# A causal step in the contraction rows, and triangles cleared on GpSimd, in place of the mask products

**Profile.** How to read it: one execution, slowest core, us unless ns; L and a number is a source line. 1 busy time by engine, 2 the same in 40 slices (tenths; PEclk the granted TensorE clock), 3 DMA queues, 4 the chain that set the end, 5 groups by cost and what they waited for, 6 DMA issues and landing times. The chain is left out here.

```text
span 1798.0 us, 27979 instructions
## 1 busy us (share of the span) xinstructions
PE 1684.9 (94%) x9970; PEld 1020.1 (57%) x9971; DVE 1041.0 (58%) x2452; ACT 774.4 (43%) x1575; POOL 675.3 (38%) x643
## 2 busy tenths in 40 slices
PE   5999999679999999999999999999999999799898
PEld 4777777434445455555555555544544533578686
DVE  5433332467687676767666676766767610534366
ACT  2222222115454565655555555555555565411110
POOL 4500000005673453553453544454345255223350
PEclk9999999759999999999999999999999999899899
DMA  6655554663705504603702801900900500455596
GB/s 220 215 184 180 188 196 154 163 99 75 118 8 106 87 13 83 109 13 70 123 13 46 146 14 26 166 8 11 188 8 7 200 7 7 146 165 163 185 394 228
DMA packets 96927, 203.59 MB, mean 113 GB/s; under 512 B 10908, under 2 KB 28348, under 8 KB 91164
## 3 DMA queue, kind: packets, MB, share of 16 engines
q1 hardware_dynamic: 87592, 178.56, 38.5%
q0 software_dynamic: 9216, 23.47, 4.2%
HBM read 122.46 MB, written 79.01 MB: 112 GB/s over the span
## 5 line engine op out<-in xcount | busy, mean ns | idle before, releaser
L1035 ACT ACTIVATE probs_sb<-score_ps 128x512 f32<-128x512 f32 (+3 forms) x1280 | 608.8, 545 | 484.2 <-PE score_ps L1099 186.4
L919 POOL TENSOR_TENSOR pair_sum<-probs_sb 128x512 f32<-128x512 f32 x384 | 480.4, 1283 | 449.7 <-ACT probs_sb L1035 350.7
L942 DVE TENSOR_REDUCE part_max<-max_ps 128x1 f32<-128x512 f32 x768 | 473.4, 679 | 264.1 <-PE max_ps L1064 263.8
L1064 PE MATMUL max_ps<-k_aug,q_aug 104*128 104x512 f32 (+3 forms) x1280 | 536.3, 428 | 27.2 <-DMA q_aug<-q_rows_d 21.7
L1096 PE MATMUL score_ps<-q_aug,k_aug 106*128 106x512 f32 (+3 forms) x1280 | 493.8, 393 | 23.7 <-ACT probs_sb L1035 13.6
L1096 PEld LDWEIGHTS score_ps<-q_aug,k_aug 106*128 106x128 f32 x1280 | 245.3, 192 | 175.5 <-issue 110.7
L1064 PEld LDWEIGHTS max_ps<-k_aug,q_aug 104*128 104x128 f32 x1280 | 252.3, 198 | 134.1 <-DVE part_max L942 75.3
L1141 PE MATMUL acc_ps<-probs_sb,v_sb 128*32 128x512 f32 (+3 forms) x2560 | 296.4, 542 | 0.0
L938 DVE CUSTOM_DVE_ANT_0 max_ps<-max_ps,mask_row 128x384 f32<-128x384 f32 (+3 forms) x512 | 238.2, 515 | 65.9 <-PE max_ps L1064 64.3
L1141 PEld LDWEIGHTS acc_ps<-probs_sb,v_sb 128*32 128x32 f32 x2560 | 73.5, 111 | 120.9 <-issue 98.3
L613 DVE SCALAR_TENSOR_TENSOR st_lo<-group_ps,st_hi 128x512 fp32r<-128x512 f32 x64 | 44.2, 691 | 139.3 <-ACT st_hi L660 139.2
(11 more groups left out here) (175 smaller groups left out, 1735.9 us busy)
## 6 DMA issues: line engine op xcount, KB each, us to landing
k_aug<-k_hi_d SPq DMA_DIRECT2D x14, 1024.0 KB
q_aug<-q_hi_d SPq DMA_DIRECT2D x14, 1024.0 KB
slot_y_d<-y_rows SPq DMA_DIRECT2D x39, 256.0 KB, 2.1
xn_d<-xn SPq DMA_DIRECT2D x8, 1024.0 KB, 5.5
q_hi_d<-st_hi SPq DMA_DIRECT2D x32, 256.0 KB, 3.5
q_lo_d<-st_lo SPq DMA_DIRECT2D x32, 256.0 KB, 3.7
k_hi_d<-st_hi SPq DMA_DIRECT2D x32, 256.0 KB, 2.5
k_lo_d<-st_lo SPq DMA_DIRECT2D x32, 256.0 KB, 2.8
```

The lines of the kernel that those rows point to most:

```text
L919: nc.gpsimd.tensor_tensor(pair_sum[:, p % 2, hh], probs[:, s0, hh], probs[:, s1, hh], ALU.add).then_inc(pair_added, 1)
L942: nc.vector.tensor_reduce(part_max[:, hh * QT + i, kc:kc + 1], max_ps[:, bank, 0:w], AX.X, ALU.max).then_inc(max_taken, 1)
L1035: nc.scalar.activation(probs[:, r % P_SLOTS, hh, off:CH], score_ps[:, (r * HG + hh) % S_BANKS, off:CH], ACT.Exp).then_inc(exp_done, 1)
L1064: nc.tensor.matmul(max_ps[:, bank, 0:w], q_aug[0:ROW_MAX, half, hh, i * P:(i + 1) * P], k_aug[0:ROW_MAX, half, hh, kc * CH:kc * CH + w], s ...
```

**Timings so far.**

- median of 3 runs (lowest to highest): 1805.18 us (1797.81 to 1812.32)
- the profiled execution: 1799.71 us, span 1798.0 us, mean granted clock 0.967
- TensorE (PE) busy: 1684.9 us, 94%
- VectorE (DVE) busy: 1041.0 us, 58%
- ScalarE (ACT) busy: 774.4 us, 43%
- GpSimd (POOL) busy: 675.3 us, 38%
- score products, L1096: x1280, 493.8 us, mean 393 ns
- mask products, L1099: x512, 118.9 us, mean 232 ns
- maxima's products, L1064: x1280, 536.3 us, mean 428 ns
- VectorE's maxima, L942: x768, mean 679 ns
- GpSimd's pair sums, L919: x384, 480.4 us, mean 1283 ns

**Computes.**

```python
# x: (2, 2048, 512), 16 heads of 32, attention in fp32 with ALiBi and a causal mask
xn = _layernorm(x)
qkv = jnp.einsum('bsd,de->bse', xn, W_qkv)
q, k, v = heads(qkv)
attn = jnp.einsum('bhqd,bhkd->bhqk', q, k) / math.sqrt(32)
attn = attn + alibi_bias(seq_len, 16)[None] + causal_mask(seq_len)[None, None]   # -inf where key > query
attn = softmax(attn, axis=-1)
y = jnp.einsum('bhqk,bhkd->bhqd', attn, v)
attn_out = y.reshape(x.shape) @ W_o
# a top-1 mixture of 8 experts (512 x 512) works on the same xn
out = x + attn_out + ffn(xn)
```

**Modification.** The mask product after each diagonal score product goes, with its two constant tiles. The diagonal rounds' score products contract over 122 rows in place of 106. The 16 added rows are held in both tiles: on the query side row s is one where the query lies in the s-th block of 32 of its chunk, on the key side it is -2^100 for keys from the next block of 32 on. So a score is masked whenever its key lies in a later block of 32 than its query. Within a block of 32 the triangle stays, and one GpSimd instruction per diagonal round (four heads, 128 by 128 each) sets it to zero in the probabilities, after the exponential. TensorE's row sums and value products of that round wait for this instruction. The rows are built once, stored to DRAM, and loaded with two more transfers beside each load of the first two groups.

The diff, with the declarations of the tiles and the building of the rows cut:

```diff
@@ -44,6 +44,10 @@
 ROW_MAX = ROW_ALIBI + 2 * QC
 ROWS = ROW_MAX + 2
 AUG_ROWS = ROWS - ROW_ALIBI
+SUB = DH
+STEPS = CH // SUB
+DIAG_ROWS = ROWS + STEPS
+MASKED = -2.0 ** 100
 
 
 
...
@@ -151,8 +157,9 @@
 INVERT_AT = {(LAST_ROUND[c] + 2 + k) % NR: ((LAST_ROUND[c] + 2 + k) // NR, c, k)
              for c in range(QC) for k in range(INVERT_STEPS)}
 
-Y_BEFORE_PAIR = {min([p for p in range(NPAIR) if PAIR_LAST[p] > (LAST_ROUND[c] + 2 + INVERT_STEPS) % NR] or [NPAIR]):
-                 ((LAST_ROUND[c] + 2 + INVERT_STEPS) // NR, c) for c in range(QC)}
+SUMMED_OR_CLEARED = sorted([*PAIR_LAST.values(), *DIAG_OF])
+Y_BEFORE_ROUND = {min(r for r in SUMMED_OR_CLEARED if r > (LAST_ROUND[c] + 2 + INVERT_STEPS) % NR):
+                  ((LAST_ROUND[c] + 2 + INVERT_STEPS) // NR, c) for c in range(QC)}
 
 
 class Memory:
...
@@ -409,6 +415,18 @@
                 nc.gpsimd.memset(one_f[:], 1.0).then_inc(filled, 1)
                 nc.gpsimd.memset(zero_f[:], 0.0).then_inc(filled, 1)
 
+                nc.gpsimd.memset(steps[:, 0], 1.0).then_inc(step_made, 1)
+                nc.gpsimd.memset(steps[:, 1], 0.0).then_inc(step_made, 1)
+                pool.wait_ge(step_made, 2)
+
+                nc.gpsimd.affine_select(out=steps[:, 0], in_=steps[:, 0], compare_op=ALU.is_ge, fill=0.0, base=0,
+                                        pattern=[[1, CH]], channel_multiplier=-SUB).then_inc(step_made, 1)
+                nc.gpsimd.affine_select(out=steps[:, 1], in_=steps[:, 1], compare_op=ALU.is_ge, fill=MASKED, base=SUB - 1,
+                                        pattern=[[-1, CH]], channel_multiplier=SUB).then_inc(step_made, 1)
+                pool.wait_ge(step_made, 4)
+                nc.gpsimd.affine_select(out=steps[:, 0], in_=steps[:, 0], compare_op=ALU.is_ge, fill=0.0, base=SUB - 1,
+                                        pattern=[[-1, CH]], channel_multiplier=SUB).then_inc(step_made, 1)
+
                 nc.gpsimd.memset(tri[:], 1.0).then_inc(made, 1)
                 nc.gpsimd.memset(ones_bf[:], 1.0).then_inc(made, 1)
                 nc.gpsimd.iota(rank_i[:], [[-1, E]], base=E, channel_multiplier=0).then_inc(made, 1)
...
@@ -431,6 +449,8 @@
                 pool.wait_ge(group_done, 1)
                 pool.wait_ge(filled, 2)
                 q_row, k_row = (t.rearrange("r h (s n) -> r (h s) n", n=KEYS) for t in (m.q_rows_d, m.k_rows_d))
+                pool.wait_ge(step_made, 5)
+                pool.dma_start(m.steps_d.rearrange("t r n -> r t n"), steps[:]).then_inc(rows_stored, 16)
                 for r in (2 * QC, 2 * QC + 1):
                     pool.dma_start(k_row[r], one_f[:, 0:KEYS]).then_inc(rows_stored, 16)
                     pool.dma_start(q_row[r], zero_f[0:HG * EIGHTS, 0:KEYS]).then_inc(rows_stored, 16)
...
@@ -775,8 +795,10 @@
         accs_left, inverted, y_done = sem("accs_left"), sem("inverted"), sem("y_done")
         token = sb("token", [P, NT], I32)
         SCATTERS = 4
+        cleared = sem("cleared")
         token_made, tokens_stored = sem("token_made"), sem("tokens_stored")
         AUG = 16 * 8
+        FIRST_AUG = AUG + 16 * 2
         MAX_ROWS = 16 * 2 * HG
 
         def groups(eng, step):
...
@@ -807,6 +829,13 @@
                     sp.dma_start(k_aug[ROW_ALIBI:ROWS, half, :, here].bitcast(F32),
                                  m.k_rows_d.rearrange("r (g h) n -> g r h n", h=HG)[gb][:, :, here]).then_inc(loaded, 16)
                     sp.dma_start(q_aug[ROW_ALIBI:ROWS, half, :, here].bitcast(F32), m.q_rows_d[:, :, here]).then_inc(loaded, 16)
+                    if isinstance(g, int) and g < 2:
+
+                        times = HG * (here.stop - here.start) // CH
+                        for aug, t in ((q_aug, 0), (k_aug, 1)):
+                            sp.dma_start(aug[ROWS:DIAG_ROWS, half, :, here].bitcast(F32).rearrange("r h (c n) -> r (h c) n", n=CH)
+                                         if times > HG else aug[ROWS:DIAG_ROWS, half, :, here].bitcast(F32),
+                                         m.steps_d[t].unsqueeze(1).to_broadcast([STEPS, times, CH])).then_inc(loaded, 16)
 
                 def load(g, half):
 
...
@@ -898,26 +927,40 @@
                     pool.wait_ge(inverted, (n + 1) * INVERT_STEPS)
                     nc.gpsimd.tensor_tensor(y_sb[:, cc % 2], y_sb[:, cc % 2], den_sb[:, cc % 2], ALU.mult).then_inc(y_done, 1)
 
+                def add_pair(p, r1, first, exps, used):
+
+                    s0, s1 = (r1 - 1) % P_SLOTS, r1 % P_SLOTS
+                    if not (first and p < 2):
+
+                        pool.wait_ge(pair_used, used + (p - 1))
+                    for hh in range(HG):
+                        pool.wait_ge(exp_done, exps + (r1 * HG + hh + 1))
+                        nc.gpsimd.tensor_tensor(pair_sum[:, p % 2, hh], probs[:, s0, hh], probs[:, s1, hh],
+                                                ALU.add).then_inc(pair_added, 1)
+
+                def clear(r, exps):
+
+                    cc, jb = ROUNDS[r]
+                    off = (jb - TPC * cc) * P
+                    square = probs[:, r % P_SLOTS, :, off:off + P]
+                    pool.wait_ge(exp_done, exps + (r + 1) * HG)
+                    nc.gpsimd.affine_select(out=square, in_=square, compare_op=ALU.is_ge, fill=0.0, base=0,
+                                            pattern=[[0, HG], [1, P]], channel_multiplier=-1).then_inc(cleared, 1)
+
                 def step(g, half, first, last):
                     exps, used = base(pool, g, NSU), base(pool, g, NPAIR)
-                    for p in range(NPAIR + 1):
-                        if p in Y_BEFORE_PAIR:
-                            back, cc = Y_BEFORE_PAIR[p]
+                    for r in SUMMED_OR_CLEARED:
+                        if r in Y_BEFORE_ROUND:
+                            back, cc = Y_BEFORE_ROUND[r]
                             if not (first and back):
                                 normalise(g - back, cc)
-                        if p == NPAIR:
-                            break
-                        if first and 1 <= p <= NT // SCATTERS:
-                            place_tokens(p - 1)
-                        r1 = PAIR_LAST[p]
-                        s0, s1 = (r1 - 1) % P_SLOTS, r1 % P_SLOTS
-                        if not (first and p < 2):
-
-                            pool.wait_ge(pair_used, used + (p - 1))
-                        for hh in range(HG):
-                            pool.wait_ge(exp_done, exps + (r1 * HG + hh + 1))
-                            nc.gpsimd.tensor_tensor(pair_sum[:, p % 2, hh], probs[:, s0, hh], probs[:, s1, hh],
-                                                    ALU.add).then_inc(pair_added, 1)
+                        if r in DIAG_OF:
+                            clear(r, exps)
+                        else:
+                            p = PAIR_OF[r]
+                            if first and 1 <= p <= NT // SCATTERS:
+                                place_tokens(p - 1)
+                            add_pair(p, r, first, exps, used)
 
                 groups(pool, step)
                 normalise(G - 1, QC - 1)
...
@@ -1069,12 +1112,12 @@
                     for dg, kind, n in events:
                         if (dg, kind, n) == (1, UNIT, 0):
 
-                            pe.wait_ge(aug_loaded[1 - half], AUG * ((g + 1) // 2 + 1))
+                            pe.wait_ge(aug_loaded[1 - half], FIRST_AUG + AUG * ((g + 1) // 2))
                         if isinstance(g, int) and g == 0 and (dg, kind, n) == (0, UNIT, OF_CHUNK[1][0]):
-                            pe.wait_ge(first_loaded[1], AUG)
+                            pe.wait_ge(first_loaded[1], FIRST_AUG)
                         if isinstance(g, int) and g == 0 and (dg, kind, n) == (0, UNIT, OF_CHUNK[QC - 1][0]):
 
-                            pe.wait_ge(aug_loaded[0], AUG)
+                            pe.wait_ge(aug_loaded[0], FIRST_AUG)
                         bank, earlier = banks[dg, kind, n]
                         bank_free(earlier, g, taken)
                         if kind == UNIT:
...
@@ -1087,18 +1130,14 @@
 
                     cc, jb = ROUNDS[r]
                     off = max(0, jb - TPC * cc) * P
-                    diag = jb >= TPC * cc
                     u = r * HG + hh
                     back, e = earlier_user(u, S_BANKS, NSU)
                     if not (first and back):
 
                         pe.wait_ge(exp_done, exps + (e + 1 - back * NSU))
-                    last = nc.tensor.matmul(score_ps[:, u % S_BANKS, off:CH], k_aug[0:ROWS, half, hh, jb * P:(jb + 1) * P],
-                                            q_aug[0:ROWS, half, hh, cc * CH + off:(cc + 1) * CH], start=True, stop=not diag)
-                    if diag:
-                        last = nc.tensor.matmul(score_ps[:, u % S_BANKS, off:off + P], m.ident_bf[:], m.mask_kq[:],
-                                                start=False, stop=True)
-                    last.then_inc(scored, 1)
```

(28 more changed lines are left out.)

**Effect.** The edit cost 0.95% of the run time.

The changed kernel is slower: 1818.6 us (median of 7 runs, 1814.67 to 1826.39) against 1804.03 us before, a ratio of 1.0095 with a 95% interval of 1.0073 to 1.0118. The profiled execution after took 1822.14 us (span 1820.3), the one before 1799.71.

The account below looks back on a forecast made before the run. The prediction took TensorE to set the pace in attention, with VectorE's maxima holding it in narrow rounds. From 1805 us it took 30 us for mask products and added 2 us: 1777 us, range 1750 to 1796 us.

Parts of the forecast that it names:

- 30 us gained from the mask products: In attention, about half of the mask products' 61 us on TensorE was to come back: 30 us.
- 1 to 3 us lost to transfers: The extra transfers ahead of the first maxima in attention may cost 1 to 3 us.
- reckoned at 61 us: In TensorE's attention stream, 512 mask products at about 0.12 us each were to cost about 61 us.
- 0.12 us read from two pairs of score products: In attention, score products start 0.59 us apart with a mask product between, 0.46 without: about 0.12 us, not 232 ns.
- the share that comes back: In each diagonal stretch, 0.7 of the gain in two wide rounds, a quarter in two narrow: about half of 61 us.
- a quarter there: Rounds with 256 and 128 queries: VectorE's reductions turn most of the gain into waiting; a quarter comes back.
- 0.7 in the wide rounds: In the two wide rounds of each diagonal stretch, 0.7 of the gain from the mask products comes back.
- The clears hide: 128 GpSimd clears should hide, needed over 4 us later, save perhaps for the last round of a group.
- 0.7 to 1.2 us that I had estimated: One GpSimd clear, four times the elements of a 292 ns select, should take 0.7 to 1.2 us.
- The estimate of 13 to 19 us a group: GpSimd's clears take 13 to 19 us per group at most, on an engine about half busy in attention.
- The added contraction rows lengthened nothing: In the diagonal score products, the added rows were to lengthen no product.
- The strongest way to a slower kernel: GpSimd's clears come late, behind its pair sums; TensorE waits 115 us against 61 us gained: 1859 us.

**Why the prediction was wrong.**

The forecast was 1777 us, 30 us gained from the mask products and 1 to 3 us lost to transfers; measured were 1818.6 us against 1804.03. Both terms were wrong: about 6 us were gained and 20 us lost, which together give the measured change. Of the eight groups of heads that attention works through, groups 1 to 6 are called middle groups below.

**The main cause of the loss: the transfers of the step rows, priced at 1 to 3 us, cost 20 us.** The ten added transfers (2.1 MB) fill 16 partitions of the two tiles for the first two groups, and TensorE waits for them. The kernel before with nothing but these transfers added, read by nobody, took 1823.9 us against 1803.8 us (ratio 1.0119, 1.0077 to 1.0161), and the changed kernel with them and the 16 contraction rows taken out took 1798.35 us, 20 us less than 1818.6. The step of the prediction that failed is this term of the sum. It took the transfers for something small beside a large load. But that load is what attention waits for at its start: TensorE's four waits there were 31.2 us in the trace before and 52.4 us in the trace after. The same four waits were 50.4 us in the kernel before with the transfers added, and 31.7 us in the changed kernel with them taken out. Half of the bytes stand ahead of group 0, in one queue before the row maxima that the first score product needs (9.54 us of waiting became 15.28), and the other half at the end of group 1's load, whose tail of rows moved only 91 GB/s at a full DMA share, where transfers to 32 partitions just before moved 207. Whether the few partitions or the smaller packets make that tail slow is open. The page before showed this wait already, as 21.7 us of idle time of the maxima products that a transfer ended.

**The gain: the mask products were reckoned at 61 us, of which half should come back; about 6 came back.** With the step rows taken out, which leaves the mask products out and the clears in, the kernel is at 0.9967 of the one before (0.9945 to 0.999), or 5.5 us by medians. The price of a mask product was of the right size but too high: with VectorE's maxima halved and the next group's load all but gone it was 0.083 us (a group of 130.1 us became one of 124.8), against 0.12 us read from two pairs of score products; 512 of them are then 42 us, not 61. The step that failed is above all the share that comes back. The prediction saw that VectorE holds the stream in the narrow rounds and gave it a quarter there, but gave 0.7 in the wide rounds, and reckoned the rest of a group as TensorE's. In one diagonal stretch, with its four rounds and 16 masks, the two wide rounds took 4.08 us with masks (838.30 to 842.38) and 3.76 without (867.81 to 871.57), 0.3 us for 8 masks, where 0.12 us each and a share of 0.7 make 0.7 us; the two narrow rounds up to the row sums took 4.69 us in both (to 847.07 and to 876.26), so there nothing came back. VectorE was busy for 4.71 of the 4.77 us before and for all 4.76 us after in that narrow part, with the maxima, a transpose and a reciprocal. The wait of the maxima's weight loads for VectorE's reductions is this gain in another place. First the kernel before, 600 to 1300 us (total, times, longest us), then the changed one:

```profile
PEld max_ps L1064 <- DVE part_max L942: 37.6, 143, 0.4
```

```profile
PEld max_ps L1107 <- DVE part_max L985: 72.7, 262, 0.4
```

That VectorE swallowed most of it is shown by the runs in which only its work differs: with the next group's load all but gone, taking the masks out was worth 5.3 us a group with its maxima halved and 1.5 us with whole maxima. No run halved the maxima and kept the loads.

**A second limit that the prediction did not have: the next group's load.** In the real kernel even those 1.5 us are missing: a middle group took 139.35 us before, 139.43 after and 139.6 without the step rows. Early in each group a store of the results stands in SyncE's queue behind the next group's load, ScalarE waits for that store before it empties the accumulators, and TensorE waits for ScalarE. ScalarE's wait in the kernel before:

```profile
886.08 0.60 ACT L1019 ACTIVATE acc_sb<-acc_ps 128x512 f32<-128x512 f32 x1 [3.89 <-DMA y_d<-acc_sb]
```

The released product, in TensorE's timeline before and then after:

```profile
887.22 0.80 PE L1096 MATMUL score_ps<-q_aug,k_aug 106*128 106x512 f32 x1 [2.62 <-ACT probs_sb L1035]
...
890.76 1.92 PE L1141 MATMUL acc_ps<-probs_sb,v_sb 128*32 128x512 f32 x16
```

```profile
916.03 0.80 PE L1139 MATMUL score_ps<-q_aug,k_aug 106*128 106x512 f32 x1 [2.62 <-ACT probs_sb L1078]
...
919.64 3.06 PE L1183 MATMUL acc_ps<-probs_sb,v_sb 128*32 128x512 f32 x16
```

It comes 44.4 us after the group before has ended in the one (842.85 to 887.22) and 43.9 us in the other (872.10 to 916.03): what comes earlier in that stretch is waited away. Lifting the load alone took 2.9 us off a group of the kernel before, and TensorE's wait was gone. That the queue is the path from the load to this wait is read from the traces; only the size of the load was tried. How the last 1.5 us per group are shared between this wait and a longer stretch at half the clock (below) stays open.

**The last group gained, but mostly by the clock.** It has no maxima beside its later rounds: 125.52 us became 121.05. But in the kernel before with the transfers added, where all masks are there, it took 122.25 us (1428.16 to 1550.41). The windows of the last group show why, in the kernel before, in this one and in the changed one (start:end, length, busy time and instructions of PE, PEld, DVE, ACT, POOL, granted clock, DMA share, GB/s):

```profile
1401.36:1526.88 125.52, 122.31 (x799) 53.28 (x798) 34.51 (x76) 71.20 (x158) 64.92 (x52) 0.97 0.19 69
```

```profile
1428.16:1550.41 122.25, 119.02 (x799) 52.78 (x798) 34.51 (x76) 71.20 (x159) 64.98 (x52) 1.00 0.19 70
```

```profile
1428.52:1549.57 121.05, 116.08 (x744) 49.12 (x742) 34.44 (x75) 70.41 (x158) 74.25 (x67) 1.00 0.20 72
```

At a granted clock of 1.00 in both, 64 masks were worth 1.2 us there; the other 3.3 us are a lower clock in the trace before. What holds the last group back without the maxima is open.

**The clears hide, as predicted.** One clears four squares in 635 ns, a little under the 0.7 to 1.2 us that I had estimated, and 16 of them are 10 us a group. (The estimate of 13 to 19 us a group was a slip at its lower end: 16 times 0.7 is 11.) TensorE's waits for them are 0.2 us in the row sums and 0.6 us in the pair sums' weight loads, over the whole kernel. The added contraction rows lengthened nothing that can be seen: groups of 139.4 us with them and of 139.6 us without. The strongest way to a slower kernel that was named (late clears, 1859 us) did not come; the kernel got slower by a term that had been held for small.

**What to carry to other kernels.**

An engine that reads 94% busy may still be paced by another one in each burst: before a cheap instruction is taken out, see whether the engine that feeds or drains the same buffers is already busy without a break in that stretch, for then the instruction fills a wait. A one-time load is priced at the place where it stands in its queue and by the rate of transfers like it, not by its bytes at the mean rate; here 2.1 MB, priced at 1 to 3 us, cost 20 us in the loads of the first two groups. To learn what a part is really worth, take it out a second time with the suspected limit lifted, and compare those two kernels with each other.

**What the runs showed of the hardware.**

Transfers that fill 10 or 16 partitions from partition 96 up moved 86 to 91 GB/s while the DMA share read as full; transfers to 32 partitions in the same load, with larger packets, moved over 200 GB/s.

After the same wait of 2.62 us, at the same place of a group, the granted clock stayed at half (1.2 GHz) for longer in the changed kernel. The sixteen 512-column products shown above took 1.92 us at a granted clock of 1.00 before, and 3.06 us at 0.60 after (windows of the two stretches, columns as above):

```profile
890.70:892.60 1.90, 1.90 (x17) 0.42 (x16) 1.14 (x5) 0.60 (x1) 1.90 (x3) 1.00 0.05 12
```

```profile
919.60:922.60 3.00, 3.00 (x17) 0.60 (x16) 1.06 (x3) 0.53 (x1) 3.00 (x4) 0.60 0.02 6
```

That is 1.1 us in this group. It isn't so in every group. In the 12 us from 43 us after the end of the group before, the mean granted clock was 0.86 in five of the six middle groups before and 1.00 in one. In the changed kernel it was 0.72 in four and 0.86 in two, and with the step rows taken out 0.86 in three and 0.72 in three. Why it came back later wasn't tried.
